# Zeroing the unused rows of a key ring by DMA instead of GpSimd, and a new place for three loads in SyncE's queue

## The chip, the cores and the metric

The kernel runs as one program on the 8 cores of one Trainium2 chip. Each core computes 128 of the 1024 tokens and repeats the work on keys and values; the cores exchange nothing. Cores 0 to 3 lie on one die, cores 4 to 7 on the other. The metric is the device time in microseconds (us) of the slowest core, as the median of several executions. One further execution was taken by the hardware profiler; its rows are used below, and its zero is the first instruction of the core in question.

## The reference

Two transformer blocks are computed on x (1024 tokens of 128 features), with one conditioning vector and a context of 6404 rows of 128 features. Everything is float32, with 16 heads of 8 dimensions. Cut to what matters:

```
# block 0 (ada-norm with silu(cond) @ ada_w)
h = layer_norm(x) * (1 + scale_msa) + shift_msa
x = x + (mha(q, k, v of h @ qkv_w) @ self_o_w + self_o_b) * gate_msa      # "own":   1024 keys
q = layer_norm(x, norm2_g, norm2_b) @ q_w + q_b
x = x + mha(q, k, v of context @ kv_w) @ cross_o_w + cross_o_b            # "cross": 6404 keys
x = x + mlp(layer_norm(x) * (1 + scale_mlp) + shift_mlp) * gate_mlp
# block 1
xq, xkv = ada_ln(x, cond, Wss_q), ada_ln(context, cond, Wss_kv)
x = x + mha(xq @ Wq, xkv @ Wkv) @ Wp + bp                                 # "last":  6404 keys
```

## The kernel before, in words

**Three attentions, one after the other.** `OWN`, `CROSS` and `LAST` each go over 8 pairs of heads. For a pair, TensorE first scores queries against all keys in chunks of 512 columns (L1070) and VectorE reduces each chunk to row maxima (L806). The maxima are cut into three bfloat16 parts, turned by TensorE (L1045) and copied into the queries (L799, L800), so that the second scoring (L1087), which lays keys along partitions, has the maximum already subtracted. ScalarE takes the exponentials (L622), and TensorE multiplies them with the values (L1107). Each engine has its own program, written out by hand; semaphores order the engines, and within an engine everything runs in the order of the code.

**Keys are split.** A projected chunk of keys (TensorE L991, ScalarE L566 and L574) is cut into three bfloat16 parts `kp` by subtracting, casting and subtracting again: on VectorE in the early chunks (L771, L772, L773, `split_keys`), on GpSimd in the later ones (L515, L517, L519). The parts are stored in DRAM (`k_parts`; by SyncE's queue L371 for own keys, by GpSimd's queue L527 for cross keys) and loaded back, pair by pair, into one of four ring slots `keys0` to `keys3` (L388, `load_pair`, six DMAs a pair).

**The ring.** A slot is 128 partitions x 6528 columns of bfloat16. Each half of 64 partitions has three rows of ones (L404, `load_ones`), 48 rows of key parts, and 13 rows that hold nothing (`ROWS_USED` is 51). Own and most later pairs score over 51 rows. The first two pairs of `CROSS` and `LAST` (`PADDED`) score over all 128 rows with zero-padded queries, so the 13 unused rows of a half must then hold zeros. In the kernel before, GpSimd clears all four slots whole, each in 8 pieces of 128x408 float32 (L503, 32 memsets), and the ones of a slot wait for its pieces (`rows_cleared`).

**The start.** Own rows are normalised, own keys are projected and split, and own queries are placed in pairs' rows (L1032). Seven of the 13 context chunks are then projected and split (`EARLY`); chunk 2 stands behind the modulation products (L1202). The other six context chunks are worked "beside" own attention. SyncE's queue issues, in this order: the own stores, a piece of the transposed context (`load_ctx_t(2)`), ones and keys of own pairs 0 to 3, `load_ctx_t(3)`, the late weights (L414), two chunks of raw context rows `nat` (L364, read by VectorE at L713 in batches 4 to 12 of own attention, for the keys of `LAST`), and then own pairs 4 to 7, each of which waits until the pair four before it has been scored. Behind these come the cross pairs 0 to 3: columns 0 to 5119 as 24 DMAs (the cut loads), a wait for the last context chunk's store (L395), and the rest of the columns as 24 more, and two more `nat` chunks.

**The clock.** TensorE's granted clock has two levels, 1.2 and 2.4 GHz, which the rows show as 0.50 and 1.00. `keep_busy` (L1008) puts matmuls without a use into some waits.

Of the kernel before, what the change touches and what calls it, by code (L numbers as in the profile page):

```python
# [31 lines left out]
P = 128  # L32
# [26 lines left out]
CUT = 10 * CHUNK  # L59
HEAD = 2  # L60
HEAD_AT = 4
PIECES = 8
PADDED = 2
IDLE = {"finish": 1, "heads": 4, "heads_t": 1, "turn": 8, "queries": 2, "place": 5, "first": 3, "maxima": 2}

# [83 lines left out]
def block_program(nc, a, out):  # L149
# [51 lines left out]
    with ExitStack() as ctx:  # L201
# [5 lines left out]
        def sem(name):  # L207
            if name not in sems:
                sems[name] = ctx.enter_context(nc.semaphore(name))
            return sems[name]  # L210
# [115 lines left out]
        def ones_and_zeros(pool, at, n):  # L326

            if at.keys % P:
                nc.gpsimd.memset(values[at.name][:, at.tiles - 1, :, :], 0.0).then_inc(sem("pool"), 1)
                pool.wait_ge(sem("pool"), n + 1)  # L330
                nc.gpsimd.memset(values[at.name][0:at.keys % P, at.tiles - 1, :, 2 * DH:VW], 1.0
                                 ).then_inc(sem(f"{at.name}_ones"), 1)
            full = at.keys // P
            nc.gpsimd.memset(values[at.name][:, 0:full, :, 2 * DH:VW], 1.0).then_inc(sem(f"{at.name}_ones"), 1)
# [5 lines left out]
        def _(sp):  # L340
# [58 lines left out]
            load_ctx_t(2)  # L399

            def load_ones(i):
                sp.wait_ge(sem("rows_cleared"), 1 + (i + 1) * PIECES)
                for half in range(2):
                    sp.dma_start(ring[i][HALF * half:HALF * half + PARTS, :].bitcast(F32), a["ones"]  # L404
                                 ).then_inc(sem(f"ones_loaded{i}"), 16)
# [5 lines left out]
                    load_ones(p)  # L411
                load_pair(OWN, p)
            load_ctx_t(3)
            sp.dma_start(w[:, W_EARLY:, :], a["w"][:, W_EARLY:, :]).then_inc(sem("w_loaded"), 16)  # L414
            for c in chunks["last"][:HEAD]:
                load_nat(c)
            for p in range(SLOTS, PAIRS):
                load_pair(OWN, p)

            for c in chunks["cross"][CUT // CHUNK - STORES:CUT // CHUNK]:  # L420
                sp.wait_ge(*stored(c))
# [23 lines left out]
        def _(pool):  # L445
# [51 lines left out]
            pool.wait_ge(sem("own_q_normed"), 1)  # L497
            ones_and_zeros(pool, OWN, 4)
            nc.gpsimd.memset(padded[:, :, :].bitcast(F32), 0.0).then_inc(sem("rows_cleared"), 1)
            wide_cols = CTX_TILES * P // PIECES  # L500
            for i, r in enumerate(ring):
                for k in range(PIECES):
                    nc.gpsimd.memset(r[:, k * wide_cols:(k + 1) * wide_cols].bitcast(F32), 0.0  # L503
                                     ).then_inc(sem("rows_cleared"), 1)
                if i == 0:
                    ones_and_zeros(pool, CROSS, 4)
            step = 0

            def split(c):
# [456 lines left out]
        def _(pe):  # L966
# [69 lines left out]
            def event(at, e):  # L1036
                what, p, chunks, half = at.events[e]
                bank, _ = at.maximum_bank(e)
                if e >= 2:

                    pe.wait_ge(sem(f"{at.name}_max_free"), e - 1)
                if what == "turn":
                    pe.wait_ge(sem(f"{at.name}_max_split"), p + 1)
                    for s in range(2):
                        last = nc.tensor.transpose(ps[HALF * s:HALF * s + PARTS, bank, 0:P // 2].bitcast(BF16),  # L1045
                                                   max_parts[:, p % 2, s, :], ident16[:, :])
                    last.then_inc(sem(f"{at.name}_max_scored"), 1)
                    return
                n = PAIRS * at.index + p
                if p == 0 and (e == 0 or 4 <= e < 2 * ((at.chunks + 1) // 2) - 1):  # L1050
                    keep_busy(at, "maxima" if e else "first")
                late = at is CROSS and p < SLOTS
                if half == 0 and (CUT // CHUNK in chunks if late else 0 in chunks):

                    pe.wait_ge(sem(f"pair_loaded{n % SLOTS}"), 16 * 6 * (n // SLOTS + 1))
                if chunks[0] == 0 and half == 0:
                    if at is OWN and p < SLOTS:
                        pe.wait_ge(sem(f"ones_loaded{p}"), 16 * 2)
                    if late:
                        pe.wait_ge(sem(f"cut_loaded{p}"), 16 * 6)  # L1060

                    pe.wait_ge(sem(f"{at.name}_q_placed"), 1 + PLACED.index(next(g for g in PLACED if p in g)))
                    if at is CROSS and p == 0:
                        pe.wait_ge(sem("pads_zeroed"), SLOTS)
                for k, c in enumerate(chunks):
                    c0, width = c * CHUNK, at.chunk_width(c)
                    rows, q = rows_of(half), queries[at.name][rows_of(half), p, :]
                    if at is not OWN and p < PADDED:
                        rows, q = slice(0, P), padded[:, p, half * P:(half + 1) * P]
                    last = nc.tensor.matmul(ps[:, bank + k, 0:width], q,  # L1070
                                            ring[n % SLOTS][rows, at.ring_at + c0:at.ring_at + c0 + width],
                                            start=True, stop=True)
                last.then_inc(sem(f"{at.name}_max_scored"), 1)
# [226 lines left out]
```

## Time and profile before

| quantity | value |
|---|---|
| median of 3 runs | 499.34 us (497.94 to 500.87) |
| the profiled execution, its own time | 498.41 us |
| its span on the slowest core, core 1 | 496.6 us (cores: 486.5 to 496.6) |
| mean granted clock of a core | 0.947 to 0.964 |
| busy share of the span, core 1 | PE 88%, VectorE 73%, ScalarE 61%, GpSimd 25% |
| moved by DMA, core 1 | 42.72 MB, mean 86 GB/s |

The device time is 1.8 us above the span of the slowest core, for what lies ahead of the first and behind the last instruction. The busy shares are means over stages with different limits: start (to about 50 us), own attention (to about 114 us), cross attention (to about 310 us) and the last one. A stage is read from the engine's rows in that stretch and from what ended each wait.

### The profile page before, as it was taken

To read this page: it belongs to the slowest core of one execution; us is meant where nothing else is said; L and a number is where in the kernel's file an instruction comes from. 1 tells how busy PE (TensorE), PEld (TensorE's weight loads), DVE (VectorE), ACT (ScalarE), POOL (GpSimd) and SP (SyncE) were. 2 spreads that over 40 slices of the span, in tenths; PEclk is the share of its full clock that TensorE was granted. 3 is DMA by queue.
4 is the path that set the end of the run, shared out by engine and by line. 5 is a ranking of instruction groups with operands and counts; after the bars stand their busy time and mean duration, and the time that the engine had idled before them with its cause. 6 is when DMAs were issued, how large, how long until landed. Compare 5 with 4: busy or idle time off the path is not lost.

```text
span 496.6 us, 11481 instructions; the slowest of 8 cores (486.5 to 496.6 us)
## 1 busy us (share of the span) xinstructions
PE 435.5 (88%) x4644; PEld 207.6 (42%) x4644; DVE 363.0 (73%) x870; ACT 304.7 (61%) x385; POOL 125.0 (25%) x172
## 2 busy tenths in 40 slices
PE   5767699878999999999999898887999999999885
PEld 5455254334434444444444443432344444444432
DVE  5768758727999888888888700397999999999801
ACT  1627156633447878787877788222467777677684
POOL 3933054570422434444444321000000000000000
PEclk9879569999999999999999989997999999999989
DMA  7358954994305564828111106993052562400000
GB/s 199 114 155 172 230 132 110 167 218 81 106 2 89 89 119 88 128 83 141 33 44 34 34 33 95 137 140 46 1 83 47 74 98 44 62 2 3 1 1 7
DMA packets 16685, 42.72 MB, mean 86 GB/s; under 512 B 3756, under 2 KB 10032, under 8 KB 14944
## 3 DMA queue, kind: packets, MB, share of 16 engines
q1 hardware_dynamic: 15224, 37.06, 39.8%
q0 software_dynamic: 1408, 4.92, 3.6%
q8 instruction: 37, 0.61, 0.6%
q14 instruction: 16, 0.13, 0.1%
HBM read 31.28 MB, written 10.69 MB: 85 GB/s over the span
## 4 chain that ended last, share of the span: by engine, by line
PE 61%; DVE 27%; issue 4%; ACT 4%; POOL 2%; DMA 2%; SPq 0%; POOLq 0%; DVEq 0%; ACTq 0%
PE ps L1107 20%; DVE max_part L806 18%; PE ps L1070 16%; PE ps L1087 10%; PE ps L991 5%; PE ps L1001 4%; ACT probs L622 2%; DVE kp L772 2%; PE ps L973 2%; DMA w<-in_w 2%; PE ps L1118 1%; DVE kp L773 1%; DVE kr L771 1%; PE ps L1032 1%; PE ps L1008 1%
## 5 line engine op out<-in xcount | busy, mean ns | idle before, releaser
L806 DVE TENSOR_REDUCE max_part<-ps 128x1 f32<-128x512 f32 (+2 forms) x422 | 279.4, 698 | 44.8 <-PE ps L1070 41.4
L622 ACT ACTIVATE probs<-ps 128x1024 f32<-128x1024 f32 (+1 forms) x224 | 224.7, 1009 | 104.1 <-PE ps L1087 103.2
L1107 PE MATMUL ps<-probs,last_values 128*17 128x256 f32 x816 | 67.0, 395 | 2.2 <-ACT probs L622 1.6
L1107 PE MATMUL ps<-probs,cross_values 128*17 128x256 f32 x816 | 65.7, 387 | 1.4 <-ACT probs L622 1.3
L1087 PE MATMUL ps<-cross_queries,keys 51*128 51x128 bf16 x816 | 62.4, 220 | 0.2 <-DVE cross_queries L800 0.2
L1070 PE MATMUL ps<-keys,last_queries 51*128 51x512 bf16 (+1 forms) x156 | 57.3, 377 | 2.1 <-DVE max_part L806 2.0
L1070 PE MATMUL ps<-keys,cross_queries 51*128 51x512 bf16 (+1 forms) x156 | 53.9, 375 | 5.8 <-DVE max_part L806 2.3
L1087 PE MATMUL ps<-last_queries,keys 51*128 51x128 bf16 x816 | 54.0, 221 | 0.5 <-DVE last_queries L800 0.5
L471 POOL TENSOR_TENSOR rstd<-mv,minus_half 128x4 f32<-128x4 f32 (+2 forms) x19 | 17.3, 912 | 106.7 <-DVE mv L726 106.7
L1087 PEld LDWEIGHTS ps<-cross_queries,keys 51*128 51x128 bf16 x816 | 38.3, 94 | 10.6 <-issue 8.9
L1087 PEld LDWEIGHTS ps<-last_queries,keys 51*128 51x128 bf16 x816 | 36.4, 95 | 12.8 <-issue 9.8
L1070 PE MATMUL ps<-keys,padded_queries 128*128 128x512 bf16 (+1 forms) x104 | 35.9, 391 | 5.5 <-DVE max_part L806 3.1
L858 DVE TENSOR_REDUCE num<-ps 128x16 f32<-128x64 f32 x24 | 4.2, 215 | 48.4 <-PE ps L1118 48.4
L515 POOL TENSOR_TENSOR kr<-kf,kp 128x512 f32<-128x512 f32 (+1 forms) x19 | 21.0, 1104 | 60.6 <-ACT kp L574 60.6
L1070 PEld LDWEIGHTS ps<-keys,cross_queries 51*128 51x128 bf16 x156 | 14.5, 93 | 46.0 <-issue 23.6
L566 ACT ACTIVATE kf<-ps,cols 128x512 f32<-128x512 f32 (+1 forms) x28 | 18.9, 674 | 21.0 <-PE ps L991 19.2
L1070 PEld LDWEIGHTS ps<-keys,last_queries 51*128 51x128 bf16 x156 | 14.5, 93 | 39.6 <-DVE max_part L806 32.8
L1008 PE MATMUL ps<-place,ident 128*128 128x512 bf16 x94 | 26.0, 381 | 1.2 <-DVE max_part L806 0.7
L1107 PEld LDWEIGHTS ps<-probs,last_values 128*17 128x17 f32 x816 | 14.0, 96 | 24.1 <-issue 17.2
L1107 PEld LDWEIGHTS ps<-probs,cross_values 128*17 128x17 f32 x816 | 14.0, 95 | 22.4 <-issue 12.9
L519 POOL TENSOR_TENSOR kp<-kr,kp 128x512 bf16<-128x512 f32 (+1 forms) x19 | 21.0, 1105 | 1.5
L1070 PEld LDWEIGHTS ps<-keys,padded_queries 128*128 128x128 bf16 x104 | 9.6, 97 | 27.9 <-DVE max_part L806 19.5
(140 smaller groups left out, 478.8 us busy)
## 6 DMA issues: line engine op xcount, KB each, us to landing
keys<-last_k_parts SPq DMA_DIRECT2D x48, 200.1 KB, 9.1
keys<-cross_k_parts SPq DMA_DIRECT2D x24, 200.1 KB, 7.2
cross_k_parts<-kp POOLq DMA_DIRECT2D x12, 384.0 KB, 10.7
last_k_parts<-kp SPq DMA_DIRECT2D x12, 384.0 KB, 2.9
keys<-cross_k_parts SPq DMA_DIRECT2D x24, 160.0 KB, 12.5
nat<-in_ctx SPq DMA_DIRECT2D x12, 256.0 KB, 2.9
keys<-own_k_parts SPq DMA_DIRECT2D x48, 32.0 KB, 3.8
last_values<-in_ctx_t SPq DMA_DIRECT2D x1, 1024.0 KB, 7.9
```

What stands on the lines that cost most here:

```text
L471: nc.gpsimd.tensor_tensor(rstd[:, slot, 0:tiles], mv[:, slot, 0:tiles, 1], minus_half[:, 0:tiles], ALU.pow).then_inc(sem("roots"), 1)
L515: nc.gpsimd.tensor_tensor(kr[:, i, r], kf[:, i, r], parts(0), ALU.subtract).then_inc(sem("pool_split"), 1)
L519: nc.gpsimd.tensor_tensor(parts(2), kr[:, i, r], parts(1), ALU.subtract).then_inc(split_done(c)[0], 1)
L566: nc.scalar.activation(kf[:, c.index % 2, 0:c.rows], ps[:, banks(c)[1], 0:c.rows], ACT.Identity, bias=KEYS[c.at.name][1])
L622: nc.scalar.activation(probs[:, g % 2, :, 0:n, :].rearrange("p s t q -> p s (t q)"), src, ACT.Exp, scale=SCALE).then_inc(sem(f"{at.name}_e ...
L806: nc.vector.tensor_reduce(max_part[:, p % 2, half, k:k + 1], src.rearrange("p b n -> p (b n)"), AX_X, ALU.max).then_inc(sem(f"{at.name}_ma ...
L991: nc.tensor.matmul(ps[:, banks(c)[1], 0:c.rows], KEYS[c.at.name][0], source(c)[:, 0:c.rows], start=True, stop=True).then_inc(sem("keyed"), 1)
L1001: last = nc.tensor.matmul(ps[0:r, banks(c)[2], t * P:(t + 1) * P], source(c)[:, t * P:t * P + r], VALUES[c.at.name], start=True, stop=True)
L1008: nc.tensor.matmul(ps[:, M_BANK + 1, :], ident16[:, :], place[:, 0:2, 0:2, :].rearrange("p s j r -> p s (j r)"), start=True, stop=True)
L1070: last = nc.tensor.matmul(ps[:, bank + k, 0:width], q, ring[n % SLOTS][rows, at.ring_at + c0:at.ring_at + c0 + width], start=True, stop=True)
L1087: last = nc.tensor.matmul(ps[:, S_BANK + 2 * (g % 2) + half, n * P:(n + 1) * P], keys[rows_of(half), at.ring_at + t * P:at.ring_at + (t + ...
L1107: last = nc.tensor.matmul(ps[32 * n:32 * n + VW, O_BANK, 0:2 * P], values[at.name][:, t, p, :], probs[:, g % 2, :, n, :], start=(t < TILES ...
```

## The change

GpSimd's 32 memsets of the ring and the wait of `load_ones` for them are removed. Eight DMAs on SyncE's queue, behind own pair 7 and ahead of the cut loads, fill the 13 unused rows of each half of each slot from a new input of zeros (13 x 6404 bfloat16, 166.5 KB each, 1.33 MB in all). TensorE waits for them (`rows_zeroed`) ahead of the first cross scores. The two `nat` loads and the late weights move from ahead of own pair 4 to behind own pair 5, the `nat` loads first. Nothing else is changed.

```diff
@@ SyncE
             def load_ones(i):
-                sp.wait_ge(sem("rows_cleared"), 1 + (i + 1) * PIECES)
                 for half in range(2):
...
             load_ctx_t(3)
-            sp.dma_start(w[:, W_EARLY:, :], a["w"][:, W_EARLY:, :]).then_inc(sem("w_loaded"), 16)
+            load_pair(OWN, SLOTS + 0)
+            load_pair(OWN, SLOTS + 1)
             for c in chunks["last"][:HEAD]:
                 load_nat(c)
-            for p in range(SLOTS, PAIRS):
-                load_pair(OWN, p)
+            sp.dma_start(w[:, W_EARLY:, :], a["w"][:, W_EARLY:, :]).then_inc(sem("w_loaded"), 16)
+            load_pair(OWN, SLOTS + 2)
+            load_pair(OWN, SLOTS + 3)
+            for r in ring:
+                for first in (ROWS_USED, HALF + ROWS_USED):
+                    sp.dma_start(r[first:first + HALF - ROWS_USED, 0:CTX].bitcast(F32), a["zeros"]).then_inc(sem("rows_zeroed"), 16)
@@ GpSimd
             nc.gpsimd.memset(padded[:, :, :].bitcast(F32), 0.0).then_inc(sem("rows_cleared"), 1)
-            wide_cols = CTX_TILES * P // PIECES
-            for i, r in enumerate(ring):
-                for k in range(PIECES):
-                    nc.gpsimd.memset(r[:, k * wide_cols:(k + 1) * wide_cols].bitcast(F32), 0.0
-                                     ).then_inc(sem("rows_cleared"), 1)
-                if i == 0:
-                    ones_and_zeros(pool, CROSS, 4)
+            ones_and_zeros(pool, CROSS, 4)
@@ TensorE
                     if at is CROSS and p == 0:
                         pe.wait_ge(sem("pads_zeroed"), SLOTS)
+                        pe.wait_ge(sem("rows_zeroed"), 16 * 2 * SLOTS)
```

SyncE's queue around own attention, before: L404 loads ones, L348 the context, L414 the late weights, L364 raw rows, L388 pairs.

```order
L388 DMA keys<-own_k_parts 16x1024 x6
L348 DMA last_values<-in_ctx_t 128x1796
L414 DMA w<-in_w 128x1920
L364 DMA nat<-in_ctx 128x512 [waits normalised] x2
L388 DMA keys<-own_k_parts 16x1024 [waits own_scored]
L388 DMA keys<-own_k_parts 16x1024 x5
...
L388 DMA keys<-own_k_parts 16x1024 [waits own_scored]
L388 DMA keys<-own_k_parts 16x1024 x5
L388 DMA keys<-cross_k_parts 16x5120 [waits cross_keys_stored3,cross_keys_stored4,cross_keys_stored2,cross_keys_stored5,cross_keys_stored1,cross_keys_stored0]
```

The same place of the changed program, whose line numbers are one to a few off (L387 loads pairs, L363 raw rows, L416 the weights, L421 the zeros):

```order
L347 DMA last_values<-in_ctx_t 128x1796
L387 DMA keys<-own_k_parts 16x1024 [waits own_scored]
L387 DMA keys<-own_k_parts 16x1024 x5
L387 DMA keys<-own_k_parts 16x1024 [waits own_scored]
L387 DMA keys<-own_k_parts 16x1024 x5
L363 DMA nat<-in_ctx 128x512 [waits normalised] x2
L416 DMA w<-in_w 128x1920
L387 DMA keys<-own_k_parts 16x1024 [waits own_scored]
L387 DMA keys<-own_k_parts 16x1024 x5
L387 DMA keys<-own_k_parts 16x1024 [waits own_scored]
L387 DMA keys<-own_k_parts 16x1024 x5
L421 DMA keys<-in_zeros 13x3202 x8
```

Raw rows and weights now stand behind two pairs that wait for own scores, and the zeros stand between own pair 7 and the cross loads. GpSimd's program at the start, before:

```order
L334 MEMSET own_values 128x64 [waits own_q_normed]
L499 MEMSET padded_queries 128x256
L503 MEMSET keys 128x408 x8
L329 MEMSET cross_values 128x136
L331 MEMSET cross_values 4x8 [waits pool]
L334 MEMSET cross_values 128x400
L503 MEMSET keys 128x408 x24
L527 DMA cross_k_parts<-kp 128x3x512 [waits keys_split] x7
```

and in the changed program:

```order
L333 MEMSET own_values 128x64 [waits own_q_normed]
L502 MEMSET padded_queries 128x256
L328 MEMSET cross_values 128x136
L330 MEMSET cross_values 4x8 [waits pool]
L333 MEMSET cross_values 128x400
L524 DMA cross_k_parts<-kp 128x3x512 [waits keys_split] x7
```

The 32 clearing memsets are gone from it, and nothing has come in their place on that engine.

## Rows read from the trace of the kernel before

**Rows 1.** Cores: the span of each and its mean granted clock.

```profile
core 1: 496.6 us, clock 0.947
...
core 4: 486.5 us, clock 0.964
```

**Rows 2.** Timeline, core 1: start, length, engine, line, instruction, count, idle before. VectorE.

```profile
17.66 0.43 DVE L772 CAST kp<-kr 128x512 bf16<-128x512 f32 x1
...
19.45 8.62 DVE L772 CAST kp<-kr 128x512 bf16<-128x512 f32 x1
...
50.49 2.35 DVE L806 TENSOR_REDUCE max_part<-ps 128x1 f32<-128x1024 f32 x2
```

**Rows 3.** Timeline of GpSimd, core 1.

```profile
18.70 9.10 POOL L503 MEMSET keys<- 128x408 f32 x24
```

**Rows 4.** Timeline of TensorE, core 1.

```profile
29.71 2.74 PE L1032 MATMUL ps<-qp,place 128*128 128x128 bf16 x24 [7.66 <-DVE qp L789]
...
72.11 1.16 PE L1001 MATMUL ps<-w,last_values 128*128 128x128 f32 x8
...
77.54 1.16 PE L1001 MATMUL ps<-w,last_values 128*128 128x128 f32 x8
...
114.54 1.02 PE L1070 MATMUL ps<-keys,padded_queries 128*128 128x512 bf16 x4 [0.39 <-issue]
...
127.23 0.59 PE L1070 MATMUL ps<-keys,padded_queries 128*128 128x512 bf16 x2
```

**Rows 5.** Timeline of VectorE, core 4.

```profile
18.00 0.68 DVE L772 CAST kp<-kr 128x512 bf16<-128x512 f32 x1
...
39.33 2.35 DVE L806 TENSOR_REDUCE max_part<-ps 128x1 f32<-128x1024 f32 x2
...
68.28 0.29 DVE L713 BATCH_NORM_STATS2 stats<-nat 128x6 f32<-128x128 f32 x1
```

**Rows 6.** Timeline of TensorE, core 4.

```profile
20.64 1.51 PE L1032 MATMUL ps<-qp,place 128*128 128x128 bf16 x24 [0.55 <-DVE qp L789]
...
54.11 0.61 PE L1087 MATMUL ps<-own_queries,keys 51*128 51x128 bf16 x8
...
57.57 1.16 PE L1001 MATMUL ps<-w,last_values 128*128 128x128 f32 x8
62.10 0.58 PE L1070 MATMUL ps<-keys,own_queries 51*128 51x512 bf16 x1 [3.38 <-issue]
...
69.06 1.16 PE L1001 MATMUL ps<-w,last_values 128*128 128x128 f32 x8
...
106.99 0.81 PE L1070 MATMUL ps<-keys,padded_queries 128*128 128x512 bf16 x3 [0.17 <-issue]
```

**Rows 7.** Timeline of SyncE's queue, core 4.

```profile
47.88 26.64 SPq L388 DMA_DIRECT2D keys<-own_k_parts  x24
```

**Rows 8.** Windows, core 1: busy by engine, granted clock, DMA share, GB/s.

```profile
28.00:30.00 2.00, 0.29 (x3) 0.29 (x4) 1.90 (x6) 0.00 (x0) 0.00 (x0) 0.50 0.13 44
...
104.00:110.00 6.00, 3.73 (x17) 1.40 (x15) 2.26 (x11) 0.37 (x1) 5.71 (x12) 1.00 1.03 275
310.00:324.00 14.00, 11.23 (x57) 5.76 (x58) 4.48 (x18) 3.34 (x11) 1.11 (x2) 1.00 1.03 137
```

**Rows 9.** DMA issues, core 1, 0:130: count, KB each, median us to landing.

```profile
keys<-cross_k_parts SPq DMA_DIRECT2D x24, 160.0 KB, 12.5
```

**Rows 10.** Timelines of SyncE's queue, core 1, from 85 us and from 112 us.

```profile
84.99 38.22 SPq L388 DMA_DIRECT2D keys<-cross_k_parts  x48
...
111.67 11.55 SPq L388 DMA_DIRECT2D keys<-cross_k_parts  x23
123.26 0.89 SPq L364 DMA_DIRECT2D nat<-in_ctx  x2
```

**Rows 11.** The `nat` loads' line, core 1, 0:130: to landing.

```profile
DMA to landing us min/median/max: 3.1/11.5/20.0
```

**Rows 12.** Timeline of VectorE, core 1, at the first `nat` tile in cross.

```profile
135.88 0.28 DVE L713 BATCH_NORM_STATS2 stats<-nat 128x6 f32<-128x128 f32 x1
```

More of the change, by code:

```diff
@@ L61 @@
 HEAD_AT = 4
-PIECES = 8
 PADDED = 2
@@ L1287 @@
     shared = {
-        "x_all": x.reshape(-1, P, P).transpose(1, 0, 2), "w": w, "cols": cols, "rows": rows, "place": place, "ones": ones, "ctx_t": context.T,
+        "zeros": np.zeros((HALF - ROWS_USED, CTX // 2), np.float32), "x_all": x.reshape(-1, P, P).transpose(1, 0, 2), "w": w, "cols": cols, "rows": rows, "place": place, "ones": ones, "ctx_t": context.T,
         "ctx": context[:whole].reshape(-1, P, P).transpose(1, 0, 2), "ctx_rest": context[whole:],
```

## The prediction

> **What bounds the kernel now.** I read the spans of the cores first, because the metric is the slowest: core 1 needs 496.6 us and core 4 only 486.5 [rows 1], with the same program. I then laid the engines' timelines of these two cores beside each other, stage by stage, to see where the 10 us arise. They arise in the first 50 us. On core 1 the second cast of the key split takes 8.62 us, where the first, of the same shape, takes 0.43 [rows 2]. GpSimd is clearing the ring all that time: its last 24 memsets run back to back from 18.70 to 27.80 [rows 3], and the cast ends at 28.07, 0.27 us behind the last of them. The row stands for seven cores, each with a cast of 8.62 us that ends with the memsets. On core 4 the same cast came at 18.00, in the same clearing, and took 0.68 [rows 5]. So core 4 shows, in this very execution, what a start without the block looks like. Nothing else runs during the block: the query split stands behind the cast on VectorE, the placement L1032 waits for it with TensorE idle for 7.66 us [rows 4], and SyncE's store of own keys waits for the split.
>
> Behind that idle time TensorE is at its lower clock (0.50 from 28 to 30 us, [rows 8]): the placement's 24 matmuls take 2.74 us on core 1 [rows 4] against 1.51 on core 4, which idled 0.55 ahead of them [rows 6]. The first maxima of own attention begin at 50.49 on core 1 [rows 2] and at 39.33 on core 4 [rows 5]. The first cross scores begin at 114.54 and 106.99 [rows 4, 6], so core 4 gives back 3.6 of its 11.2 us within own attention. From the first cross scores to the end both need much the same: 496.6 - 114.54 = 382.1 and 486.5 - 106.99 = 379.5 us.
>
> Where core 4 gives it back is seen in TensorE's waits: it idles 3.38 us ahead of a first scoring at 62.10 with no engine as releaser [rows 6]. That is the first chunk of own pair 4, whose load was issued from 47.88 [rows 7], behind 960 KB of weights and two `nat` chunks in SyncE's queue. From the end of the same value projection to the end of the next (L1001) core 4 takes 69.06 - 57.57 = 11.49 us, core 1 77.54 - 72.11 = 5.43 [rows 4, 6]; the stall with the lower clock after it costs 6.06.
>
> **The clearing goes.** Term 1: the second cast returns from 8.62 to the first one's 0.43 us [rows 2], so the path is 8.19 us shorter. Core 4's 0.68 [rows 5], with memsets beside it, is the upper price of the cast. What GpSimd still fills at the start (ones, padded queries) is less than before, and stands ahead of the splits.
>
> Term 2: from the placement's start to the first maxima core 1 takes 50.49 - 29.71 = 20.78 us [rows 2, 4] and core 4 39.33 - 20.64 = 18.69 [rows 5, 6]. The 2.09 us between them go with the idle time and the lower clock. The bounds are 0 (the clock falls all the same) and 2.09; I take 2.09, since the 7.66 us of idle that preceded the fall vanish. Together 10.28 us.
>
> The same term gets a test from a rule. The cast's end lies 0.27 us behind the last memset and its start 0.75 us behind that of a train of 24 [rows 2, 3], so it waited for the whole train. The Trainium skill, in "SBUF — State Buffer", section "Who interferes with whom", says that VectorE's casts and GpSimd contend for one pair of ports, and that the one that comes second is blocked for the whole instruction of the other. By that rule as worded the wait is one memset, 9.10 / 24 = 0.38 us, and term 1 would be 0.4 and not 8.19. The row disagrees on the length, and the row decides the sum.
>
> **The two loads and the weights move.** On SyncE's queue `nat` now waits for the scores of own pair 1, the sixth pair's condition. On core 4 those end at 54.11 + 0.61 = 54.72 [rows 6]. Six issues for pair 5 at 11.55 / 23 = 0.50 each [rows 10] make 57.7, the first `nat` issue 0.45 (0.89 / 2, [rows 10]) makes 58.2, and with 3.1 to landing [rows 11], the least of the four, it is there at 61.3. VectorE wants it at 68.28 on core 4 [rows 5], which is 62.2 without the 6.06 of the stall. So it arrives 0.9 us early on a core as quick as core 4, and earlier still where the clock is low. Behind it in VectorE's order stand the maxima on which TensorE waits; had it landed at the median, 11.5 [rows 11], it would be 7.5 us late. The weights, issued last, are wanted only at the end of own attention. Cost 0, bounds 0 and 7.5; I take 0, since the 960 KB now stand behind `nat`. Pair 4, in turn, no longer has these 1.5 MB ahead of it, so core 4's 6.06 do not spread to the cores that now come as early as it. That is a loss avoided and no term of its own, since core 1 had no such stall.
>
> **The zeros.** Eight issues at 0.50 take SyncE 4.0 us, which lie beside own scores. 1.33 MB at the rates of windows whose DMA share is full, 275 and 137 GB/s [rows 8], take 4.8 to 9.7 us, and they stand ahead of the cut loads. By 9.7: the six cuts of cross pair 0, issued from 84.99 [rows 10], are there at 84.99 + 3.0 + 12.5 [rows 9] + 9.7 = 110.2, before 114.54 [rows 4]. The rest of pair 0, issued from 111.3 at the earliest [rows 10], lands at 111.3 + 3.0 + 3.1 = 117.4 before, and TensorE wants it at 127.23 [rows 4]: slack 9.8. The next `nat` lands at 123.26 + 0.45 + 3.1 = 126.8, wanted at 135.88 [rows 12]: slack 9.1, so at the slow end VectorE would stall 0.6. Bounds 0 and 0.6; I take 0. The new wait of TensorE stands ahead of the first cross scores, where the zeros, ahead of the cuts, have landed.
>
> Of that price the Trainium skill has another view: "DMA: Bandwidth & Descriptors", section "Why a DMA increments its semaphore by 16 and not by 1", says that a transfer uses the largest number of engines up to 16 that divides its rows, so 13 rows use 13 of 16. By it the estimate would be 9.7 x 16 / 13 = 12.0 us, and the stall at `nat` 2.9. No row of this case shows 13 rows.
>
> **Sum.** In the profiled execution 498.41 - 8.19 - 2.09 = 488.1 us. That execution lies 0.9 below the median of the runs, 499.34, so the median becomes 489.1; I say 489.0.
>
> **Rivals.**
> The forecast: all cores start as core 4 did, own attention lasts as long as on core 1 (114.54 - 50.49 = 64.05), nothing new waits. 489.0, its own range 487.5 to 490.5. For it speaks core 4, which has done the first part already.
>
> The reordering leaves a stall in own attention. `nat` comes late to VectorE, or pair 4 is still late, and with the fall of the clock that follows it costs core 4's 6.06: 495.1. For it speaks the thin 0.9 us; against it that the queue is short when `nat` is issued.
>
> The clock returns earlier in own attention. Core 4's own attention without its stall is 106.99 - 39.33 - 6.06 = 61.60 us, 2.45 less than core 1's. If every core does that: 486.6. The slowest of eight counts, which speaks against it.
>
> The change doesn't do what it says: the cast was blocked by one memset at most, as the rule on the ports has it, and waited 8 us for something that stays. Then 499.0 to 499.3. Against it speak seven ends that fall together with the memsets, and core 4.
>
> Slower: the zeros hold up the cross loads until TensorE waits ahead of the last columns of cross pair 0. It takes back the 10.3 us from a delay of 9.8 + 10.3 = 20.1 on, and passes 501.8 (0.5% slower) from 22.6; 1.33 MB in 22.6 us is 59 GB/s, under half of the 137 measured with the same kind of long rows [rows 8]. At 25 us it would be 504.3.
>
> **How the numbers follow.** Chances: the forecast 0.58, the earlier clock 0.17, the stall 0.13, no effect 0.07, slower 0.05. The first three are faster by over 0.5% (2.5 us, about what a measurement of this kernel can tell from no change): 0.88; same 0.07, slower 0.05. The range reaches up to the stall's 495.1 and down past the earlier clock's 486.6 by the 1.4 us that the lowest run lay below the median: 485.2 to 495.1. It leaves out the last two cases and little more.
>
> **What the profile after would show.** Right: no VectorE cast above 0.7 us in the start; the placement without idle time ahead, in about 1.5 us; first maxima on core 1 near 40.2; no idle time of TensorE ahead of pair 4's first chunk; first cross scores near 104; core 4 no longer the outlier, since seven cores gain and it gains only its stall. Wrong: idle time of VectorE ahead of L713 in own attention, or TensorE waiting for a DMA at the first or eleventh chunk of a cross pair. What would break the forecast is a cast that stays long without memsets, or context columns (`load_ctx_t(2)`) that arrive after the earlier projections ask for them.

## The result, and the profile after

The changed kernel took 492.65 us (median of 4 executions, 490.74 to 493.54) where the kernel before took 498.64 us on the same chip (4 executions, 497.05 to 500.87). The ratio is 0.9857, with a 95% interval of 0.981 to 0.9905: some 7.1 us of 498.6 gained, where 10.3 were forecast. The sign was right and the size was not: 489.0 / 499.34 is 0.979, outside the interval, and 492.65 also misses the forecast's own 487.5 to 490.5. It lies in the stated range only because that was stretched up to another rival's 495.1. In the experiments below medians are of all executions and ratios of undisturbed ones alone; in two of them (e2 and e3) the die of cores 4 to 7 was disturbed in the profiled execution, so their traces are read on cores 0 to 3, and a third (e5) has only two undisturbed executions, too few for a ratio.

The profiled execution took 493.54 us. Its cores, against [rows 1]:

```profile
core 1: 489.6 us, clock 0.953
...
core 3: 491.7 us, clock 0.953
core 4: 487.6 us, clock 0.946
core 5: 484.7 us, clock 0.956
```

Core 4 is no longer the outlier. The slowest core is now core 3, and it isn't slow from the start. First the start, on core 1, as in [rows 2, 4]: VectorE's casts of the key split and the first maxima, then TensorE's placement and first cross scores. The rows of the maxima and of the placement are cut off by the view's window; whole, they take 2.35 us (x2) and 1.50 us (x24).

```profile
17.41 0.43 DVE L769 CAST kp<-kr 128x512 bf16<-128x512 f32 x1
19.20 0.43 DVE L769 CAST kp<-kr 128x512 bf16<-128x512 f32 x1
...
40.41 1.22 DVE L803 TENSOR_REDUCE max_part<-ps 128x1 f32<-128x1024 f32 x1
```

```profile
21.73 1.45 PE L1029 MATMUL ps<-qp,place 128*128 128x128 bf16 x23
...
104.44 1.02 PE L1068 MATMUL ps<-keys,padded_queries 128*128 128x512 bf16 x4 [0.40 <-issue]
```

The cast of 8.62 us is 0.43 us now, and no cast in the start of any core takes more than 0.66. The placement comes without idle time and at full clock, and the first maxima come at 40.41 instead of 50.49 us. GpSimd (core 3) fills small tiles until 15.57 us and clears nothing behind them:

```profile
14.77 0.80 POOL L333 MEMSET cross_values<- 128x400 f32 x1
24.20 0.98 POOL L524 DMA_DIRECT2D cross_k_parts<-kp  x1 [8.62 <-DVE kp L770]
```

Where the 10 us went again is seen in the slowest core's sum of three stretches: to the first maxima, from there to the first cross scores, and from those to the end. Core 1 before: 50.49 + 64.05 + 382.1 = 496.6 [rows 1, 2, 4]. The forecast: 40.2 + 64.05 + 382.1. Core 3 now: 40.18 + 65.97 + 385.55 = 491.7. The first stretch is as forecast, the second is 1.9 us too long, the third 3.5. TensorE on core 3 (start, length; the bracket is idle time ahead and what ended it):

```profile
39.10 0.65 PE L1068 MATMUL ps<-keys,own_queries 51*128 51x512 bf16 x4 [3.75 <-DMA keys<-own_k_parts]
...
45.30 0.61 PE L1068 MATMUL ps<-keys,own_queries 51*128 51x512 bf16 x2 [1.20 <-DMA keys<-own_k_parts]
...
50.28 0.58 PE L1068 MATMUL ps<-keys,own_queries 51*128 51x512 bf16 x1 [2.41 <-DMA keys<-own_k_parts]
...
106.15 1.02 PE L1068 MATMUL ps<-keys,padded_queries 128*128 128x512 bf16 x4 [0.39 <-issue]
...
185.34 0.38 PE L1085 MATMUL ps<-cross_queries,keys 51*128 51x128 bf16 x4 [1.42 <-issue]
185.65 1.50 PE L998 MATMUL ps<-w,h_t 128*128 128x128 f32 x8
```

It waits three times for loads of own pairs, ahead of pairs 0, 1 and 2 (the ninth chunk of 32, four to a pair). On core 2 such waits add up to 6.9 us, on core 7 to 0.7, on five cores there are none. The windows of core 3 (columns as in [rows 8]) show the clock behind the two places: 0.50 from 50 to 60 us, though TensorE is busy for 9.72 of these 10, and 0.64 from 185.3 to 189. The first of these is no mark of the waits: core 1, which has none, has 0.50 from 45 to 60 us as well.

```profile
50.00:60.00 10.00, 9.72 (x57) 4.83 (x57) 4.75 (x13) 4.48 (x6) 3.69 (x4) 0.50 0.28 73
...
185.30:189.00 3.70, 3.66 (x30) 2.12 (x29) 0.47 (x2) 1.62 (x2) 0.00 (x0) 0.64 0.37 111
```

The queue of SyncE on core 3 says what stood ahead of these loads:

```profile
18.82 2.17 SPq L370 DMA_DIRECT2D own_k_parts<-kp  x2
21.02 0.48 SPq L347 DMA_DIRECT2D last_values<-in_ctx_t  x1
21.55 0.99 SPq L402 DMA_DIRECT2D keys<-in_ones  x2
25.24 3.32 SPq L387 DMA_DIRECT2D keys<-own_k_parts  x6
```

The piece at 21.02 is `load_ctx_t(2)`, 1 MB. It stood there before too, but on core 1 its issue at 29.25 us was 19.35 us ahead of the first own scores; here it is 18.08 us. And GpSimd's stores of cross keys (384 KB each), which came behind the clearing and the long cast, now come thicker beside it: 3.2, 6.4 and 9.9 us behind the piece (24.20, 27.44, 30.96 us), where it was 2.5, 8.5 and 12.0 (31.75, 37.75, 41.28 us). The shorter time alone doesn't decide it: core 1, which doesn't wait, has 17.72 us between the same two points. In the view of the DMA issues of core 3 from 15 to 45 us the piece takes 10.1 us to land, and the own pairs behind it, 32 KB a DMA, a median of 7.1:

```profile
last_values<-in_ctx_t SPq DMA_DIRECT2D x1, 1024.0 KB, 10.1
...
keys<-own_k_parts SPq DMA_DIRECT2D x24, 32.0 KB, 7.1
```

On core 1 before, from 15 to 50 us, these were 7.9 and 5.3 us.

The idle time at 185 us names no releaser. Two DMA views of core 3, 176 to 181 us and 181 to 184, show what arrives there. From 171.07 us SyncE had issued the 1.2 MB of cross pair 5; the engines are full until 181, with no packet on the queue that brings program code, and it comes only in the next window:

```profile
q1 hardware_dynamic: 108, 0.69, 99.2%
```

```profile
q1 hardware_dynamic: 132, 0.30, 74.5%
q8 instruction: 1, 0.02, 3.4%
```

On core 5, which has no such idle time, that packet came between 173 and 177 us. Six of eight cores have 0.59 to 1.42 us of idle time there; before, five had 0.60 to 0.87, and core 1 had none. Counted from the core's own first cross scores, the packet starts 75.6 to 76.3 us later on the six cores with idle time, and 70.9 and 71.3 us later on the two without.

### The profile page after: what moved, and what is told of

It reads as the page before. It is cut to its first block, busy times and chain, and to the rows that moved or that the text cites. A ratio compares the mean times of both kernels' runs of the same rounds, so it can differ in the third digit from the quotient of the medians.

```text
span 491.7 us, 11458 instructions; the slowest of 8 cores (484.7 to 491.7 us)
## 1 busy us (share of the span) xinstructions
PE 431.3 (88%) x4644; PEld 205.5 (42%) x4644; DVE 355.2 (72%) x870; ACT 304.4 (62%) x385; POOL 112.7 (23%) x140
## 4 chain that ended last, share of the span: by engine, by line
PE 58%; DVE 22%; DMA 7%; issue 4%; ACT 4%; SPq 2%; POOL 2%; POOLq 0%; DVEq 0%; ACTq 0%
PE ps L1105 20%; DVE max_part L803 17%; PE ps L1068 15%; PE ps L1085 10%; DMA keys<-own_k_parts 4%; PE ps L988 4%; PE ps L998 4%; ACT probs L619 3%; SPq L387 2%; PE ps L970 2%; DMA w<-in_w 1%; PE ps L1116 1%; DMA own_k_parts<-kp 1%; PE ps L1005 1%; PE ps L1042 1%
```

## The experiments

Theory: the block of the cast is gone, as forecast; what is given back are (a) own pairs that come late behind large transfers on the same queue, since the quick start leaves these less time, and (b) program code that comes late behind the loads of cross pair 5. Rivals: the new order of the queue made the gain and not the cast; or the 1.33 MB of zeros cost what is missing. All ratios are to the kernel before on the same chip, and all were timed in 6 executions or more.

**e1: the changed kernel once more**, as the measure on this chip.

> The changed kernel once more, as the yardstick of this group. Theory (the start gains 10.1 us on every core that had the long cast; part is given back where own pairs' loads land late, 7.4 us of waits on core 3, and where an instruction fetch comes late in cross attention, 1.4 us of idle on cores 1, 3 and 6): 492.6 us within 1.5, with DMA waits of TensorE ahead of own pairs 0 to 2 again on some cores, not necessarily the same. Rival (the profiled waits were an accident of one execution): 489, no such waits.

Measured: 493.56 us, ratio 0.9879 (0.9837 to 0.9922). Now cores 7 and 0 wait for the DMA of pair 2, 5.28 and 1.11 us, and core 0 is the slowest with 490.6 us. TensorE on core 7:

```profile
52.10 0.58 PE L1068 MATMUL ps<-keys,own_queries 51*128 51x512 bf16 x1 [5.28 <-DMA keys<-own_k_parts]
```

The cores that are hit change from execution to execution; that some are hit stays.

**e2: the context piece ahead of the own stores.**

```
+            load_ctx_t(2)
             for c in chunks["own"]:
                 store_keys(c)
-            load_ctx_t(2)
```

> The changed kernel with the third piece of the transposed context (1 MB) issued ahead of the own stores, while SyncE waits for the split, instead of behind them and directly ahead of ones and own pairs. Theory (own pairs land late because this megabyte stands ahead of them in the queue): no TensorE wait for own pairs on any core, first own scores near 37.5 us on all cores, the slowest core 3 to 4 us shorter: 489.0. Rival 1 (own pairs are late because the stores of own and cross keys are slow, whatever stands ahead): waits stay, 492.6. Rival 2 (the missing 3 us are the zeros' or the fetch's): waits gone, time 491.5 to 492.6.

Measured: 490.41 us, ratio 0.9808 (0.9775 to 0.9841), some 3 us below e1. TensorE has no wait for the DMA of own pairs 0 to 3 on any core, and on cores 0 to 3 the own pairs' loads land in a median of 4.0 to 5.2 us, where the changed kernel had 5.1 to 7.1. This speaks for (a). The two intervals still touch (e1's begins at 0.9837); e6 and e7 repeat the run.

**e3: the changed kernel with the old order of raw rows, weights and own pairs.**

```
+            sp.dma_start(w[:, W_EARLY:, :], a["w"][:, W_EARLY:, :]).then_inc(sem("w_loaded"), 16)
+            for c in chunks["last"][:HEAD]:
+                load_nat(c)
             load_pair(OWN, SLOTS + 0)
             load_pair(OWN, SLOTS + 1)
-            for c in chunks["last"][:HEAD]:
-                load_nat(c)
-            sp.dma_start(w[:, W_EARLY:, :], a["w"][:, W_EARLY:, :]).then_inc(sem("w_loaded"), 16)
```

> The changed kernel with one part undone: the late weights and the two raw-row loads stand ahead of own pair 4 again, as before. Theory (these 1.5 MB are what stalled core 4 of the kernel before for 3.4 us at own pair 4, 6.1 us with the lower clock): nearly every core now shows that stall, 494.5 to 496. Rival (the order is worth nothing, the clearing was all): 492.6, no idle time ahead of pair 4.

Measured: 495.97 us, ratio 0.99 (0.9862 to 0.9937). On cores 0 to 3 the first maxima are as early as in e1 (39.3 to 40.4 us), but own attention takes 67.1 to 69.6 us, where e1 has 62.0 to 66.2 on these cores. Cores 0 and 3 idle 3.06 and 5.12 us ahead of pair 4, as core 4 did before [rows 6]. TensorE on core 3:

```profile
63.32 0.58 PE L1066 MATMUL ps<-keys,own_queries 51*128 51x512 bf16 x1 [5.12 <-issue]
```

Cores 1 and 2 lose their time earlier, 5.85 us ahead of pair 2 and 1.96 ahead of pair 3, so the stall at pair 4 is on two of four cores and not on nearly all. And the time doesn't tell e3 from e1, as their intervals overlap: what the order is worth in the whole kernel is not shown.

**e4: the kernel before, with a wait of GpSimd between two clearing memsets**, so that the same work is done with gaps.

```
                 for k in range(PIECES):
+                    pool.wait_ge(sem("rows_cleared"), 1 + i * PIECES + k)
                     nc.gpsimd.memset(...)
```

> The kernel before, with one edit: GpSimd waits for the end of each clearing memset before it issues the next, so that there is a gap between any two. Nothing else of the change. Theory (the cast waited because the memsets ran back to back, and gets in at a gap): the longest cast of the start is at most 1.2 us on all cores, placement near 21.5 to 22.5 us on core 1, then core 4's stall at own pair 4: 494 to 496 us. Rival 1 (the cast is held by the clearing as a whole, gaps or not): cast 8.6 us or longer, 498.6 to 500. Rival 2 (what held it was not the memsets): cast 8.6, 498.6.

Measured: 498.66 us, ratio 0.9994 (0.9965 to 1.0022). The time misses what the theory said, and the trace says why. GpSimd's timeline and VectorE's casts on core 1, then TensorE on core 0:

```profile
19.27 12.52 POOL L504 MEMSET keys<- 128x408 f32 x24
```

```profile
17.35 0.63 DVE L773 CAST kp<-kr 128x512 bf16<-128x512 f32 x1
19.35 0.69 DVE L773 CAST kp<-kr 128x512 bf16<-128x512 f32 x1
```

```profile
66.56 0.58 PE L1071 MATMUL ps<-keys,own_queries 51*128 51x512 bf16 x1 [6.22 <-issue]
```

With memsets of the same size on both sides of it the cast takes 0.69 us (1.19 at most, on core 0) instead of 8.62, and the first maxima come at 39.9 to 42.7. So a gap lets the cast in, on all eight cores. That much of the theory holds. A gap isn't the only way in, though: on core 4 before [rows 5], and on two cores of e5, casts of 0.45 to 0.77 us got into a train without gaps, and no run shows what sets these cores apart. Here every core now starts early in the old queue, and every core, not one of eight as before, idles 2.2 to 8.0 us ahead of pair 4. Own attention takes 68.7 to 73.2 us and eats the whole gain. GpSimd's clearing also ends only at 31.8 us on core 1, so that its stores of cross keys, due from 24, come in a heap; e3, in the same order and without the clearing, keeps a part of the gain. I had expected 494 to 496 here, because I priced the stall by the one core that had shown it.

**e5: the kernel before with the new order alone.**

> The kernel before with the new order of the two raw-row loads and the late weights alone; GpSimd still clears the ring, no zeros by DMA. Theory (order and unblocking are worth something only together: the order moves a stall that only a core with a quick start meets): a cast of 8 to 9 us stays on most cores, first maxima on those at 49 to 51 us, no stall of TensorE at own pair 4 in either case there, so the time stays, 498.0 to 500.0 when the kernel before is at 499.0. Only a core with a quick start (as core 4 had) would gain, some 4 to 5 us, and it isn't the slowest. Rival (since unblocking alone gained nothing, the new order is what made the change faster): 494 to 496.

Measured: 499.19 and 499.80 us in the two executions that can be compared, where the kernel before took 500.27 to 506.28 on this chip, 503.0 on average. These are 3.5 us less, from too few executions to tell them from nothing or from the rival's 3 to 5 us. On the same chip the kernel of e2 (run again as e6 below) gains 10 us, so the order alone is not the whole gain; whether it is worth something by itself stays open. The profiled execution shows both kinds of core beside each other:

```profile
core 0: 498.0 us, clock 0.947
...
core 2: 483.1 us, clock 0.966
...
core 6: 482.0 us, clock 0.965
```

Core 2 and core 6 escaped the block (longest casts 0.68 and 0.77 us), the six others have casts of 8.62 to 8.92 and need 492.2 to 498.0. The two that escaped don't idle ahead of pair 4, where core 4 lost its 6 us before. So the new order leaves a blocked start as it is, and takes the stall from one that isn't. That both halves are worthless alone, as the theory had it, does not follow: e3, the change without the new order, is at 0.99, with its interval below 1.

**e6: the kernel of e2 again**, as the measure for what follows.

> The changed kernel with the piece of the transposed context issued ahead of the own stores, once more, as the measure for the next two. If the gain over the changed kernel is real: ratio to the kernel before 0.978 to 0.984, no wait of TensorE for a DMA at the first scores of own pairs 0 to 3 on any core, own attention (first maxima to first cross scores) 61.5 to 65 us. If it was chance: 0.985 to 0.99, and such waits of 3 to 8 us again on one or two cores.

Measured: 493.43 us, ratio 0.9799 (0.9764 to 0.9833). The gain over the changed kernel came again: 0.9808 and 0.9799, against 0.9857 and 0.9879 of the changed kernel's two runs. It isn't as clean as expected, since own attention takes 69.0 us on core 2 and 67.2 on core 3, the two slowest. TensorE on core 2, and SyncE's queue there:

```profile
75.08 0.58 PE L1068 MATMUL ps<-keys,own_queries 51*128 51x512 bf16 x1 [4.46 <-issue]
```

```profile
59.82 0.43 SPq L416 DMA_DIRECT2D w<-in_w  x1
61.59 9.41 SPq L387 DMA_DIRECT2D keys<-own_k_parts  x12
```

This is the twenty-fifth chunk, the first of pair 6, and pair 6 is queued behind the 960 KB of late weights. The stall that the change took from pair 4 stands ahead of pair 6 on some cores.

**e7** was meant to be the kernel of e9, but went out without its edit; it is the kernel of e2 and e6 a third time.

> The same with the loads of cross pair 5 issued nine batches later.

Measured: 492.37 us, ratio 0.9787 (0.9747 to 0.9827), with stalls of 5.0 and 4.2 us ahead of pair 6 on cores 0 and 1, again the slowest.

**e8: no zeros by DMA**: e4's gaps, the new order and the early context piece on the kernel before.

> The kernel before with three edits and no zeros by DMA: GpSimd waits for each clearing memset before it issues the next, the new order of raw rows and weights, and the early context piece. Against the early context piece on the changed kernel this leaves out the 1.33 MB of zeros on the queue and puts the gapped memsets in their place. Theory (the zeros are hidden; what counts is that the cast gets in, and the queue): casts at most 1.2 us, and the same time as the early-context kernel within 1 us, ratio to before 0.978 to 0.984. Rival (the zeros cost something on the queue ahead of the cross loads): faster than it by 2 us or more, 0.974 or less. Second rival (the clearing on GpSimd costs something beside the block of the cast): slower than it by 2 us or more, 0.986 or more.

Measured: 495.32 us, ratio 0.9802 (0.975 to 0.9853), the same ratio as e6. The zeros cost nothing that this can tell, which is no more than about 3 us by the two intervals. It isn't a pure test either, as the clearing in gaps stands in their place, and the first maxima come at 40.1 to 43.8 us where e6 has 39.2 to 40.6.

**e9: e2's kernel, with cross pair 5 issued nine batches later** (`LATER = 9`).

```
-                    sp.wait_ge(sem(f"{old.name}_scored"), ((n - SLOTS) % PAIRS + 1) * old.per_pair)
+                    sp.wait_ge(sem(f"{old.name}_scored"), ((n - SLOTS) % PAIRS + 1) * old.per_pair
+                               + LATER * (at is CROSS and p == SLOTS + 1))
...
-            todo += [(CROSS.per_pair * (p + 1), load_pair, (CROSS, p + SLOTS)) for p in range(PAIRS - SLOTS)]
+            todo += [(CROSS.per_pair * (p + 1) + LATER * (p == 1), load_pair, (CROSS, p + SLOTS)) for p in range(PAIRS - SLOTS)]
```

> The early-context kernel with the loads of cross pair 5 (1.2 MB) issued nine batches later, which is about 183 to 185 us instead of 168 to 169; it is scored for the first time behind 215 us, so it can't be late. Theory (the idle time of TensorE with no releaser, 0.5 to 1.4 us at 179 to 187 us on 5 or 6 of 8 cores, is program code that arrives late behind these loads: the instruction-fetch packet stands at 175 to 184 us on the cores with the gap, 2.5 to 3.5 us later in their own time than on the cores without): no such gap on any core, the packet early on all, first cross score to the end 380 to 381.5 us on all cores instead of 380.5 to 383.4, ratio to before lower than the early-context kernel's 0.980 by 0.001 to 0.004, so 0.976 to 0.979. Rival (the gap is of another cause, such as the order of the engine's own work): gaps as before at the same places, ratio 0.979 to 0.982.

Measured: 494.93 us, ratio 0.984 (0.9789 to 0.989), no gain. But the idle time moved. On all eight cores it is gone at 178 to 188 us, and on all eight there is 2.05 to 3.42 us at 203 to 210 us. Core 7, TensorE and SyncE's queue:

```profile
207.10 2.08 PE L991 MATMUL ps<-h_t,w 128*128 128x512 f32 x2 [3.42 <-issue]
```

```profile
183.47 8.55 SPq L390 DMA_DIRECT2D keys<-cross_k_parts  x12
```

Pairs 5 and 6 are now issued back to back, 2.4 MB, and the next code packet comes late behind them. So the idle time follows the loads, which speaks for (b), and the place chosen for them was a bad one.

**e10: e2's kernel, with the weights behind own pair 7.**

```
-            sp.dma_start(w[:, W_EARLY:, :], a["w"][:, W_EARLY:, :]).then_inc(sem("w_loaded"), 16)
             load_pair(OWN, SLOTS + 2)
             load_pair(OWN, SLOTS + 3)
+            sp.dma_start(w[:, W_EARLY:, :], a["w"][:, W_EARLY:, :]).then_inc(sem("w_loaded"), 16)
```

> The early-context kernel with the 960 KB of late weights issued behind own pair 7 (ahead of the zeros) instead of ahead of own pair 6. Theory (whichever own pair is queued behind a large transfer comes late on the quick cores: in three runs of the early-context kernel TensorE idled 3.1 to 5.0 us ahead of the first chunk of pair 6, at 72 to 76 us, on one or two cores of eight, and these were the slowest): no idle time over 1.5 us ahead of pair 6 on any core, own attention 60 to 64.5 us everywhere, ratio to before 0.972 to 0.978. Rival (pair 6 is late for another reason, its wait for the scores of pair 2 or the 512 KB of raw rows): such stalls again, ratio 0.978 to 0.982. Second rival (the weights now come late for the end of own attention, or push zeros and cut loads): idle time of TensorE behind 95 us, ratio 0.982 or more.

Measured: 490.45 us, ratio 0.9761 (0.9709 to 0.9813). No idle time ahead of pair 2, 4 or 6 on any core, and own attention takes 61.5 to 64.0 us everywhere. The idle time at 180 to 184 us is still there on seven cores, 1.69 us on core 1, the slowest.

**e11: both edits, e9 and e10.**

> Both together: early context piece, weights behind own pair 7, cross pair 5 nine batches later. If both theories hold the effects add, as they lie in different stages: ratio to before 0.969 to 0.976, about 485 to 488 us where the kernel before takes 500; slowest core of the profiled execution 485 us or less. If only one holds: 0.975 to 0.979. If neither: 0.979 to 0.982.

Measured: 491.94 us, ratio 0.9776 (0.973 to 0.9822): the effect of e10 alone. The idle time stands at 202 to 205 us again, on all cores, 0.96 to 3.15 us.

**e12: the same with three batches instead of nine** (`LATER = 3`).

> The kernel with the early context piece and the weights behind own pair 7, and cross pair 5 issued three batches later instead of nine (about 174 us instead of 169). With nine batches the idle time at 180 to 187 us was gone on all 16 cores seen, but 1 to 3.4 us of it stood at 202 to 210 us instead, behind pairs 5 and 6, which were then issued back to back. Theory (idle time falls where a program-code fetch falls into a pair's loads; the fetch comes 1 to 3 us behind the issue of pair 5, and the next one 9 us later): with three batches the fetch at 170 to 175 us is ahead of the loads and the next one, at 180 to 184 us, behind most of them; pair 6 keeps its own place. No idle time over 0.5 us with no releaser at 178 to 187 us and at 200 to 211 us, first cross score to the end 380 to 382 us on all cores, ratio to before 0.971 to 0.976. Rival (the loads hit the next fetch instead): the idle time is at 188 to 194 us, end minus first cross score 382 to 385 us, ratio 0.976 to 0.980.

Measured: 486.45 us (485.08 to 489.06), ratio 0.9756 (0.9674 to 0.9838). The interval is wide, as only two executions of the kernel before could be used on this chip, and doesn't tell it from e10. The traces say more. No core has idle time over 0.5 us without a releaser at 178 to 211 us; on core 1 cross pair 5 is issued at 173.13 and code packets come at 174 to 176 and at 183 to 186 us. Over the executions of e10 and e12 the mean core needs 484.6 and 483.0 us and the slowest core of an execution, on average, 488.7 and 485.1. But they ran on two chips, on which the kernel before itself differed (its slowest core needs 501.0 and 497.0 on average), so that e12 is faster than e10 is not shown. The cores now lie close together, and the slowest, core 1, is the forecast's sum: 40.76 + 64.02 + 382.0 = 486.8.

```profile
core 0: 482.0 us, clock 0.965
core 1: 486.8 us, clock 0.953
core 2: 482.4 us, clock 0.964
core 3: 481.8 us, clock 0.966
```

```profile
40.76 2.35 DVE L806 TENSOR_REDUCE max_part<-ps 128x1 f32<-128x1024 f32 x2
```

```profile
104.78 1.02 PE L1071 MATMUL ps<-keys,padded_queries 128*128 128x512 bf16 x4 [0.39 <-issue]
```

This version beats the kernel before by 2.4% (1.6 to 3.3). Its highest time lies below the lowest of the changed kernel (490.6), but on another chip. That the changed kernel is beaten is shown on firmer ground by e10, whose interval ends at 0.9813, below the 0.9837 at which that of e1 begins, and just at the lower end, 0.981, of the first result's.

Point (a) over all profiled executions: on how many cores TensorE idled for over 1 us ahead of the first chunk of an own pair, with the longest such time in us, and what large transfer is new in the queue ahead of that pair (`load_ctx_t(3)` stands ahead of pair 4 in all). Outside the table, from pair 1 on, are the changed kernel's 1.2 us ahead of pair 1 on one core, and 1.7 to 2.0 us ahead of pair 3 on two cores of e4 and one of e3.

| kernel (cores read) | pair 2 | pair 4 | pair 6 | ahead of pairs 0 to 3; of pair 4; of pair 6 |
|---|---|---|---|---|
| before (8) | 0 | 1 (3.4) | 0 | context; weights, raw rows; none (7 cores start late) |
| e5 (8) | 0 | 0 | 2 (1.9) | context; none; raw rows, weights (6 cores start late) |
| e4 (8) | 1 (1.6) | 8 (8.0) | 0 | context; weights, raw rows; none |
| e3 (4) | 1 (5.85) | 2 (5.1) | 0 | context; weights, raw rows; none |
| changed, e1 (16) | 4 (5.3) | 0 | 1 (1.1) | context; none; raw rows, weights |
| e8 (8) | 0 | 3 (1.6) | 1 (1.0) | none; none; raw rows, weights |
| e2, e6, e7, e9 (28) | 0 | 0 | 9 (5.0) | none; none; raw rows, weights |
| e10, e11, e12 (24) | 0 | 0 | 0 | none; none; raw rows |

## Why the prediction came out as it did

- **The clearing goes.** Right in both terms. The placement moved from 29.71 to 21.73 us on core 1, 7.98 us (term 1: 8.19), and from it to the first maxima it is 40.41 - 21.73 = 18.68 us (forecast 18.69; term 2: 2.09, measured 2.10). Together 10.08 of 10.28.
- **The rule on the ports.** The Trainium skill, "SBUF — State Buffer", section "Who interferes with whom", has the second comer blocked for the whole instruction of the first. In e4, where GpSimd waits between memsets, the trace agrees: 0.69 us on core 1, 1.19 at most, with memsets of 12.52 / 24 = 0.52 us a step. Where they follow without a gap the cast waited 8.62 us, more than 20 of them. So it matters whether the first comer ever lets go, and the row was the right price for the seven cores. On the three cores that escaped (core 4 before, two in e5) the trace agrees with the rule even without gaps: no cast took more than 0.77 us.
- **The loads and the weights move.** Right for `nat` and for pair 4: raw rows stop no one, and no core idles ahead of pair 4. Core 4's own attention went from 67.7 to 62.4 us. "That is a loss avoided and no term of its own": in e4 every core meets the stall without the new order, in e3 two of four. The times of e1 and e3 don't show what avoiding it was worth.
- **The zeros.** Nothing that shows, as taken: the first cross scores wait 0.40 us on core 1, as before [rows 4], VectorE waits for no `nat` on any core, so neither the 0.6 us nor the longer stall of the other estimate came, and e8 without them has e6's ratio.
- **What failed** is the step in the forecast's rival, "own attention lasts as long as on core 1 (114.54 - 50.49 = 64.05), nothing new waits". I had worked through the queue at pair 4 and at the cross loads, where the change moves it, and not ahead of pair 0, where it doesn't. There the 1 MB `load_ctx_t(2)` stands in both kernels. The early start leaves it less time and more company, and uncovers it: in the profiled execution own attention is 1.9 us too long on core 3 and 2.0 on core 2, and no more than 0.5 on the other six. e2 removed these waits, and with them some 3 us against e1. Why core 3 is hit and core 1 isn't stays open; the piece took 10.1 us to land on core 3, and 8.8 on core 1. I had named that piece as a danger for the projections, not for the pairs queued behind it. The rival "the reordering leaves a stall in own attention" came nearest, but put it at pair 4. It stood at pair 2, behind a piece that the reordering doesn't touch, and on some cores at pair 6, behind the weights that it moved.
- **The other 3.5 us**, from the first cross scores on, had no term at all: the forecast took core 1's 382.1, from a core that happened to have no idle time at this code packet. Another core would not have warned of it: the five with idle time before needed 381.4 to 382.1 us too. Now the six with idle time need 381.3 to 385.9, the two without 381.0 and 382.0. Laid beside core 1 of e12, instruction by instruction, core 3 is 1.4 us behind from the first cross scores to this place, 3.1 us as it starts again at 185.34, and 4.6 us behind the stretch of low clock: 1.7 us go with the idle time and 1.5 with the clock, 3.2 of the 3.5. The Trainium skill, "Runtime: NRT & Kernel Launch", section "Instruction fetch mechanics", says that an engine fetches its next page of program by a DMA queue of its own while it executes the present one, and that the cost is mostly hidden. The traces agree on e12 and on two of eight cores of the changed kernel; where a pair's loads have just filled the engines they disagree, with 0.6 to 3.4 us of idle time. That the idle time moves with these loads (e9, e11) and goes (e12) is shown; that it is the packet that TensorE waits for is read from the packet's time, not tried by itself. What removing it is worth in the whole kernel's time is not shown.
- **The sum.** For the profiled execution I forecast 488.1 us and it took 493.54. The difference is 1.9 + 3.5 = 5.4 us, the two stretches above.

## What to carry to other kernels

When a stall at the start goes, every transfer that it hid has that much less time: go through the whole queue behind it, also the parts that the change leaves alone, and ask what stands ahead of the first small load that an engine waits for. Price a stall by how many cores will reach it and not by the one that has shown it, since the slowest of eight counts. Large loads belong behind the last small one that is urgent, and their issue away from the time at which the next piece of program code is fetched; the second of these removed idle time here, and its gain in the whole kernel is not shown.

## What the runs showed of the hardware that I had not expected

- A cast of VectorE that came into a train of GpSimd's memsets without gaps waited for the whole rest of the train on seven of eight cores before and on six in e5 (8.62 to 8.92 us, more than 20 memsets). On the other three the casts got in, at 0.45 to 0.77 us each; what decides this is not known. Where GpSimd waits between the memsets (e4), a cast takes 0.4 to 1.2 us on all cores.
- A packet of program code (0.02 MB) that stood behind 1.2 to 2.4 MB of loads went with 0.6 to 3.4 us of idle time of TensorE on most cores, and on core 3 of the changed kernel with a stretch at a mean clock of 0.64 behind it.
- TensorE had the lower clock (0.50) on core 3 from 45 to 50 us, when it was busy for 1.81 of 5 us, and kept it from 50 to 60 us, when it was busy for 9.72 of 10; from 60 to 70 us it had 1.00. Core 1 had it from 45 to 60 us too, when it was busy for 14.65 of 15.
